# A searched order for the start of an attention, recurrence and experts kernel: scores of the last group in another PSUM bank, unread matmuls moved, four engines' start orders rewritten

**Trace summary.** The page is one execution under the profiler, slowest core; times in us unless marked ns, Lnnn a source line. Parts: engine busy times, 40 slices in busy tenths (PEclk is TensorE's granted clock), DMA queues, the critical chain, the costliest instruction groups (busy, mean ns, idle before and its releaser), DMA issues.

```text
span 371.8 us, 9072 instructions
## 1 busy us (share of the span) xinstructions
PE 360.4 (97%) x2514; PEld 303.6 (82%) x2514; DVE 318.1 (86%) x1163; ACT 294.4 (79%) x1141; POOL 262.8 (71%) x279
## 2 busy tenths in 40 slices
PE   6999998999999999999999999999999999999996
PEld 5588887777888888888888888888888888888875
DVE  3366899599999999999999999999999999998541
ACT  2455675458999999998989999999998999987764
POOL 4599354398778777877787778778777877777200
PEclk9999997899999999999999999999999999999999
DMA  7500000000000000000000000000000000000000
GB/s 223 217 2 0 4 0 3 0 2 2 9 8 10 8 9 8 10 9 9 10 8 10 7 11 8 12 12 8 10 8 10 8 11 7 10 10 7 10 9 14
DMA packets 7442, 6.76 MB, mean 18 GB/s; under 512 B 736, under 2 KB 6112, under 8 KB 7392
## 3 DMA queue, kind: packets, MB, share of 16 engines
q1 hardware_dynamic: 6816, 5.84, 4.9%
q10 hardware_dynamic: 576, 0.35, 0.4%
HBM read 4.09 MB, written 2.10 MB: 17 GB/s over the span
## 4 chain that ended last, share of the span: by engine, by line
PE 79%; DVE 13%; issue 3%; DMA 1%; ACT 1%; ACTq 0%; DVEq 0%
PE bank L406 69%; PE bank L564 7%; DVE kvs L1168 3%; DVE att L1177 2%; PE bank L452 2%; DVE mem L1219 2%; DMA XT<-in_x_t_dram 1%; DVE h L1239 1%; DVE rden L1160 1%; DVE bank L1231 1%; DVE bank L1224 1%; PE bank L516 1%; PE bank L508 1%; DVE bank L1128 0%; DVE CTX L1096 0%
## 5 line engine op out<-in xcount | busy, mean ns | idle before, releaser
L361 POOL TENSOR_TENSOR qc<-kvs,qn 128x512 f32<-128x512 f32 x64 | 81.5, 1273 | 50.8 <-DVE kvs L1168 50.0
L406 PEld LDWEIGHTS bank<-h,gwh 128*128 128x128 f32 x512 | 67.8, 191 | 18.7 <-DVE h L1239 14.9
L349 POOL TENSOR_TENSOR kv<-kv,qkv 128x512 f32<-128x512 f32 x64 | 80.0, 1272 | 0.2
L1168 DVE TENSOR_TENSOR_SCAN kvs<-bank,kv 128x256 f32<-128x256 f32 x128 | 79.7, 664 | 0.2 <-issue 0.2
L895 ACT ACTIVATE hid<-bank,gw 128x128 f32<-128x128 f32 x253 | 75.8, 371 | 2.8
L406 PE MATMUL bank<-rw,h 128*128 128x392 f32 (+2 forms) x192 | 74.7, 471 | 0.1
L406 PE MATMUL bank<-h,gwh 128*128 128x32 f32 x512 | 72.2, 264 | 1.8 <-DVE h L1239 1.8
L406 PE MATMUL bank<-w,hsq 128*128 128x128 f32 x512 | 64.3, 279 | 0.0
L406 PEld LDWEIGHTS bank<-w,hsq 128*128 128x128 f32 x512 | 59.9, 192 | 0.1
L406 PE MATMUL bank<-h,whw 128*128 128x64 f32 x256 | 53.0, 289 | 0.0
L924 ACT ACTIVATE gt<-bank 128x64 f32<-128x64 f32 x128 | 29.8, 233 | 25.5 <-PE bank L406 24.2
(11 more groups left out here) (118 smaller groups left out, 715.6 us busy)
## 6 DMA issues: line engine op xcount, KB each, us to landing
out_dram<-res SPq DMA_DIRECT2D x32, 64.0 KB
XT<-in_x_t_dram SPq DMA_DIRECT2D x7, 256.0 KB, 5.8
rw<-in_rw_dram SPq DMA_DIRECT2D x1, 516.0 KB, 5.7
w<-in_w_dram SPq DMA_DIRECT2D x1, 512.0 KB, 6.5
XT<-in_x_t_dram ACTq DMA_DIRECT2D x1, 256.0 KB, 5.6
aw<-in_aw_dram SPq DMA_DIRECT2D x1, 192.0 KB, 4.4
gwx<-in_gw_dram SPq DMA_DIRECT2D x1, 128.0 KB, 5.0
gwh<-in_gw_dram SPq DMA_DIRECT2D x1, 128.0 KB, 4.7
```

Source lines behind the costliest of these rows:

```text
L349: pool.tensor_tensor(kv[:, a * D:b * D, :].rearrange("p (d e) h -> p d e h", d=D // 2), kv[:, D * D + a:D * D + b, :].unsqueeze(2).broadca ...
L361: pool.tensor_tensor(qc[:, a:b, :, :], kvs[:, a * D:b * D, :].rearrange("p (d e) h -> p d e h", d=D // 2), qn[:, p, a:b, :].unsqueeze(2).b ...
L406: return pe.matmul(dst, w, rhs, start=start, stop=True, skip_group_check=True)
L1168: dve.tensor_tensor_scan(flat(kvs[:, a:b, :]), scan_mask, flat(kv[:, a:b, :]), 0.0, ALU.mult, ALU.add).then_inc(kv_sum, 1)
```

**Timings so far.**

| what | value |
|---|---|
| time, median of 3 runs | 370.85 us (369.77, 370.85, 373.18) |
| profiled execution, its own time | 373.52 us |
| its span in the profile | 371.8 us |
| busy: PE, DVE, ACT, POOL | 360.4 (97%), 318.1 (86%), 294.4 (79%), 262.8 us (71%) |
| mean granted clock of PE | 0.991 |

**Reference program.**

```python
# 1. cross attention: every token's query (16 heads of 8) against the 16 key heads of its sequence's condition vector
q = x @ Wq + bq;  k, v = cond @ Wk + bk, cond @ Wv + bv
context = softmax(q . k / sqrt(8)) . v          # softmax over 16 key heads
a = context.transpose(...) @ Wo + bo
# 2. "linear" attention with running sums over the heads axis of the stage's layout
q = softmax(a @ Wq2); k = elu(a @ Wk2) + 1; v = a @ Wv2
attn = q . (cumsum(k v) / (cumsum(k) + eps)); x = x + attn @ Wo2 + bo2
# 3. a gated recurrence over the 128 time steps, on 32 sequences at once
f, o = sigmoid([x_t, h] @ W + b)
h = o * h + (1 - o) * tanh(x_t @ Wx + bx + f * (h @ Wh + bh))
# 4. eight experts, the best two taken by a router, squared relu, added to x
```

**Patch.** Four things change, all of them in the stretch from the first groups of the second half (about 41 us) to the first step of the recurrence (about 71 us).

1. `scores_bank(15)` is Z in place of HID, so `scores(15)` waits for `s_sub` 12 (Z was last read by `less_largest(11)`) in place of 14, and `gates_bias(0)`, which writes Z, waits for all 16 in place of 12.
2. One `fill(1)` is added between `att_T(0)` and `context(13)`; the `fill(3)` between `project_out(0)` and `qkv_of(2)` becomes `fill(2)`. The fill between `context(14)` and `context(15)` and all others stay.
3. On PE the scores run ahead of the transposes and contexts; on POOL `outer(0, 0, 1)` comes right behind `outer(0, 0, 0)`, ahead of `queries` and `weigh`.
4. ACT's and DVE's lists are ordered anew with the same instructions in them. On ACT `exp_qk(1, 1)` comes ahead of `exps(13)`, and `gates_bias(0)`, `memory_bias(0)` and `qkv_bias(2)` come last. On DVE `less_max(1, 1)` comes ahead of `less_largest(13)`, `inverse_sum(8)` ahead of `less_largest(14)`, `add_dims(0, 0)`, `normalise(8)` and `add_dims(0, 1)` ahead of `less_largest(15)`, and `sum_heads(1, 2)`, `inverses(1, 1)` and `sum_heads(1, 3)` behind `normalise(15)`.

```diff
-            return (MEM, Z, MEM, Z, MEM, HID, OUT, HID)[u - QUADS]
+            return (MEM, Z, MEM, Z, MEM, HID, OUT, Z)[u - QUADS]
...
 POOL
                 outer(0, 0, 0)
+                outer(0, 0, 1)
                 queries(0, 0)
                 weigh(0, 0, 0)
-                outer(0, 0, 1)
                 weigh(0, 0, 1)
...
-                at_least(pe, s_sub, u - 1 if u not in (13, 14) else 0)
+                at_least(pe, s_sub, 0 if u in (13, 14) else 12 if u == 15 else u - 1)
...
 PE
                 scores(9)
                 qkv_of(0)
+                scores(10)
                 probs_T(8)
-                scores(10)
+                scores(11)
                 context(8)
+                scores(12)
                 probs_T(9)
-                scores(11)
-                scores(12)
+                scores(13)
+                qkv_of(1)
+                context(9)
                 probs_T(10)
-                scores(13)
                 scores(14)
-                context(9)
                 probs_T(11)
                 context(10)
-                qkv_of(1)
+                probs_T(12)
+                scores(15)
                 context(11)
-                scores(15)
-                probs_T(12)
                 probs_T(13)
                 context(12)
                 probs_T(14)
                 att_T(0)
+                fill(1, HID[:, 2 * P:])
                 context(13)
                 probs_T(15)
                 context(14)
                 fill(1, HID[:, 2 * P:])
                 context(15)
                 project_out(0)
-                fill(3, HID[:, 2 * P:])
+                fill(2, HID[:, 2 * P:])
                 qkv_of(2)
                 fill(3, HID[:, 2 * P:])
                 qkv_of(3)
...
-                    act.wait_ge(s_sub, 12)
+                    act.wait_ge(s_sub, 2 * QUADS)
```

More of the change, by code:

```diff
@@ L936, in ramp @@
                 probs_out(8)
+                exp_qk(0, 0)
+                qkv_bias(1)
                 exps(9)
-                exp_qk(0, 0)
+                exps(10)
+                exps(11)
                 probs_out(9)
-                exps(10)
-                qkv_bias(1)
                 context_raw(8)
+                qkv_out(1, 1)
+                context_raw(9)
                 probs_out(10)
-                gates_bias(0)
-                exps(11)
-                context_raw(9)
+                exps(12)
                 probs_out(11)
                 context_raw(10)
-                qkv_out(1, 1)
-                exps(12)
-                context_raw(11)
+                exp_qk(1, 1)
                 exps(13)
                 probs_out(12)
+                context_raw(11)
                 exps(14)
+                x1_bias(0)
                 probs_out(13)
-                x1_bias(0)
                 context_raw(12)
-                memory_bias(0)
+                att_out(0)
                 probs_out(14)
-                exp_qk(1, 1)
-                att_out(0)
                 exps(15)
@@ L964, in ramp @@
                 probs_out(15)
-                qkv_bias(2)
                 context_raw(14)
+                memory_bias(0)
+                gates_bias(0)
                 context_raw(15)
                 x1_out(0, 0)
+                qkv_bias(2)
                 qkv_out(2, 0)
@@ L1248, in ramp @@
                 less_largest(10)
+                largest(11)
+                key_sums(0)
                 query_sum(0, 0)
-                key_sums(0)
+                less_largest(11)
                 divisors(0)
-                largest(11)
+                largest(12)
                 inverses(0, 0)
-                less_largest(11)
-                inverses(0, 1)
                 sum_heads(0, 0)
                 sum_heads(0, 1)
-                largest(12)
+                inverses(0, 1)
@@ L1259, in ramp @@
+                head_max(1, 1)
+                less_largest(12)
+                sum_heads(0, 2)
                 largest(13)
-                less_largest(12)
+                sum_heads(0, 3)
+                less_max(1, 1)
+                less_largest(13)
                 largest(14)
-                less_largest(13)
-                sum_heads(0, 2)
-                sum_heads(0, 3)
+                inverse_sum(8)
                 less_largest(14)
-                head_max(1, 1)
                 largest(15)
+                add_dims(0, 0)
@@ L1268, in ramp @@
+                normalise(8)
+                add_dims(0, 1)
                 less_largest(15)
[L1269 to L1273, removed]
+                query_sum(1, 1)
                 inverse_sum(9)
+                key_sums(1)
                 normalise(9)
                 inverse_sum(10)
+                divisors(1)
                 inverse_sum(11)
+                inverses(1, 0)
@@ L1278, in ramp @@
+                inverse_sum(12)
+                sum_heads(1, 0)
+                sum_heads(1, 1)
                 normalise(10)
-                inverse_sum(12)
+                inverse_sum(13)
                 normalise(11)
+                inverse_sum(14)
                 normalise(12)
-                inverse_sum(13)
-                sum_heads(1, 0)
                 normalise(13)
-                sum_heads(1, 1)
+                inverse_sum(15)
+                normalise(14)
+                normalise(15)
@@ L1286, in ramp @@
                 sum_heads(1, 2)
[L1287 to L1296, removed]
                 head_max(2, 0)
                 less_max(2, 0)
+                inverses(1, 1)
                 query_sum(2, 0)
                 key_sums(2)
+                sum_heads(1, 3)
```

**Effect.** New time over old: 0.992, so faster.

| | before | changed |
|---|---|---|
| median of 17 runs each | 370.6 us (367.8 to 373.2) | 367.92 us (366.9 to 369.2) |
| ratio, 95% interval | | 0.992 (0.990 to 0.994) |
| profiled execution, span | 373.52, 371.8 us | 368.55, 366.8 us |
| granted clock, mean | 0.991 | 1.000 |
| stage from the start of `qkv_of(0)` to that of `qkv_of(3)` | 69.93 - 41.46 = 28.47 us | 64.91 - 40.43 = 24.48 us |

The kernel is 0.8% faster; 368.3 us had been forecast. The stage of the last row is the measure for all that follows, since the two profiles also start differently: `qkv_of(0)` came 1.03 us earlier in the second one, in a part that was not changed. So of the 5.0 us between the spans 4.0 belong to the change.

What follows compares the result with a forecast made beforehand. PE bounds the iterations from 92 us, so an earlier first recurrence step counts in full: 0.9 + 1.05 + 2.5 = 4.45 us (order 2.45, clock 2.0). Carried to the timed runs: 368.3 us, range 366.6 to 371.1.

Steps and rivals of the forecast that it cites:

- The place: From 92 us PE bounds the iterations, so bringing the first recurrence step forward brings the end forward by as much.
- to `probs_T(15)`: the order: Up to 59 us: reordered lists start probs_T(15) at 59.05, before 59.95, 0.9 us gained.
- to `context(15)`, with the first 2 us of the fall: From 59 us, full clock taken to hold: context(15) at 61.1, before 63.07, 1.05 us more.
- to `qkv_of(2)`: the rest of the fall, one fill less: After context(15): project_out, two fills for three, qkv_of(2) at 63.27, before 67.76, 2.5 us more.
- 2.0 for the clock and 2.45 for the order: Split of 4.45 us: without the clock's fall the kernel before gains 2.0 us; the new order alone 2.45.
- the rival that the lists give nothing: Only the clock's fall is avoided; runs without it stay at 370.3 us; chance 0.07.
- The bank: At scores(15), 48.2 to 54 us: Z avoids HID's wait for less_largest(13), worth 0.8 us at this place.
- The clock that stays up: From 54.2 to 61.0 us PE's idle time falls from 2.1 to about 1.1 us, so full clock holds.
- The rival, that it falls all the same: Clock still falls at 59.5 us, making the start 3 us later, about 371 us; chance 0.13.
- normalise(8): 54 to 59 us: on DVE it waits out POOL's outer(1, 1, 0); 0.85 us more gained if it goes first.
- A second collision: POOL also holds normalise(9), or DVE reaches add_dims later: att_T(0) slips 1.25 us, 369.5 us; chance 0.08.
- The fill removed: Before qkv_of(2): the third fill would have made its start 63.6, so removing it is worth 0.4 us.

Runs made afterwards that it cites:

- e1: The kernel before with one unread fill added between att_T(0) and context(13), no order changed; 369.87 us, ratio 0.996, stage 26.57 us.
- e2: The changed kernel without the added fill between att_T(0) and context(13); 368.47 us, ratio 0.992, stage 28.28 us.
- e6: The changed kernel with POOL's old order, outer(0, 0, 1) behind queries(0, 0) and weigh(0, 0, 0); 371.31 us, ratio 1.001.
- e5: e1 with normalise(11) and normalise(12) moved on DVE behind sum_heads(1, 1); 369.38 us, ratio 0.996, stage 25.62 us.
- e3: The changed kernel with scores(15) in HID again, waiting for s_sub 14, and the added fill in OUT; 368.62 us, ratio 0.992.
- e4: The changed kernel with normalise(8) and normalise(9) moved on DVE behind inverses(1, 0); 367.81 us, ratio 0.990, stage 24.17 us.
- e10: The changed kernel with three fills again between project_out(0) and qkv_of(2); 367.37 us, ratio 0.991, stage 24.56 us.

**Why the prediction was right, and where its terms were off.**

**The place.** That the iterations pass the start's gain on in full was right: from 301.8 to 302.0 us behind `qkv_of(3)` in all thirteen profiles.

**The sum.** Forecast 4.45 us in the terms of the profiled executions, measured 28.47 - 24.48 = 3.99. By its own parts:

| part | forecast | measured |
|---|---|---|
| to `probs_T(15)`: the order | 0.9 | (59.95 - 41.46) - (58.03 - 40.43) = 0.89 |
| to `context(15)`, with the first 2 us of the fall | 1.05 | (63.07 - 59.95) - (60.37 - 58.03) = 0.78 |
| to `qkv_of(2)`: the rest of the fall, one fill less | 2.5 | (67.76 - 63.07) - (62.68 - 60.37) = 2.38 |
| to `qkv_of(3)` | 0 | 2.17 - 2.23 = -0.06 |

The second part is the one that was most mis-sized, and what it had too small were the handovers from ACT to PE, 0.04 us each in the prediction. `context(14)` starts 0.71 us behind `probs_T(15)`, not 0.5: it follows `context(13)` through one copy, and `context(13)` starts 0.25 us behind the end of `att_out(0)` (56.87 to 57.12). `context(15)` starts 1.63 behind `context(14)`, not 1.55: `context_raw(14)` ends at 60.27, and `context(15)` starts 0.10 later. The trace of the kernel before has the same two distances: from 58.78 to 59.03, and from the end of `context_raw(13)` at 60.56 to `context(14)` at 60.66. ACT's lines, of the changed kernel and of the kernel before:

```profile
56.59 0.28 ACT L856 ACTIVATE attT<-bank 128x128 f32<-128x128 f32 x1 [0.93 <-PE bank L508]
59.86 0.41 ACT L781 ACTIVATE craw<-bank 128x288 f32<-128x288 f32 x1 [0.59 <-PE bank L406]
```

```profile
58.50 0.28 ACT L855 ACTIVATE attT<-bank 128x128 f32<-128x128 f32 x1
60.15 0.41 ACT L780 ACTIVATE craw<-bank 128x288 f32<-128x288 f32 x1 [0.86 <-PE bank L406]
```

**Clock and order.** The prediction split the gain into 2.0 for the clock and 2.45 for the order. Measured: 1.90 by e1, and 26.57 - 24.48 = 2.09 for the rest. That runs without the fall stand behind the lower times of the kernel before was shown by their clock: 369.9 us on average beside e1 and e2, against the 370.3 that had been guessed from two runs. On that chip the six executions of e2 without a fall, with the new order and without the added fill, took 367.98 us, 1.9 less than the kernel before without a fall; the rival that the lists give nothing is thereby out. e6 shows that it would have been right of a list that was changed on three engines only. That the prediction's 367.9 for executions without a fall met the measured 367.92 us is in part luck: its starting point was 0.4 us too high and its gain by the order 0.36 us too large. Of the order's 2.09 us the collision on DVE accounts for about 0.95 if it counts as in the old order (e5); the prediction had it in its working but not as a term. The bank is worth 0.16 (e3, forecast 0.8 at its place). If these add up, about 1 us is left for the order of PE, ACT and POOL together, which was not taken apart further.

**The clock that stays up.** The forecast held in all 23 executions. The rival, that it falls all the same, is right without the fill in 2 of 8, at 1.8 and 3.4 us above the others (3.8 by the stage of the longer one), where 3 had been given. So the added fill is more than hidden work: in the old order it is what keeps the clock, in the new one it is likely what turns most executions into all. Whether transposes count as activity, on which the Trainium skill (TensorE: Matmul & The Clock Gate, Part 4, PE-mode transpose) bore, stays open: no run changed transposes alone.

**normalise(8).** That POOL would be first, by 0.1 us, and that the wait would be one whole product, was right (0.06 us; 1.29 us). Its price was not: 0.31 us in place of 0.85, since PE and ACT reached `probs_T(14)` 0.43 us later than worked out (56.53 in the time of the kernel before, against 56.1), so that most of DVE's wait lay beside PE's own. The two errors met in `att_T(0)`: 57.28 against 57.35. The Trainium skill's rule (SBUF — State Buffer, "Who interferes with whom") agrees with what was seen of `normalise`: 1.29 us under a product, 0.26 for two when POOL is idle (e4). A second collision did not come: `normalise(9)` took 0.19 us.

**The fill removed.** 0.4 us forecast, 0.09 measured (e10).

**What to carry to other kernels.**

Follow each list to the point where the next stage starts and read the gain there; in the thirteen profiles `qkv_of(0)` starts at 39.43 to 41.46 us, for no reason of the change. When lists of several engines are searched together, they are one change: a single product left in its old place on POOL, an engine that was busy for only 10 of the 25 us from 40 to 65 us, took back everything. Where a tensor operation of DVE reads two SBUF operands, as `normalise` does, place it where POOL is idle, and where PE idles in small pieces, look at the granted clock of every run, not of one profile.

**What was not expected of the hardware.**

The clock of one and the same program fell in some executions and not in others: in 41 of 60 of the kernel before beside the experiments (a mean of 0.995 or below). In its profile no idle piece of PE was longer than 0.85 us between 54.2 and 61.0 us. Once it fell it stayed at 1.2 GHz although PE was then busy all the time: 6.8 us in the profile of the kernel before, at least 9.9 us in that of e2. The price goes with that length, which the mean clock of an execution tells:

| mean clock | executions of the kernel before | time on average, us |
|---|---|---|
| 0.999 to 1.000 | 19 | 369.7 |
| 0.995 | 8 | 369.8 |
| 0.989 and 0.990 | 29 | 371.6 |
| 0.986 | 4 | 372.9 |

So the shortest falls cost little here (369.95 against 369.58 us on the chip that has seven of the eight); where in the kernel they lie was not profiled. And 0.49 us of matmuls whose result no one reads, in a wait, kept the clock from falling in all 24 executions of the old order (e1, e5); in the 66 of the changed kernel and its relatives that have the fill and not e6's long wait, it did not fall either.
